# A routed attention and feed-forward kernel: the low part of x's rows moved to VectorE, four products run without their mask, statements and DMAs in a new order

## Chip, cores and metric

The kernel runs on one core of a Trainium2 chip. The metric is the time of one execution on the device, in microseconds, as the median of several runs. A profile is one further execution, recorded by the hardware profiler; its span goes from its first to its last instruction.

## What is computed

For each of 64 sequences of 128 rows and 512 columns the reference pools the rows with attention weights (a hidden layer with tanh, a score per row, a mask by the sequence's kind, softmax), routes each pooled row to some of 8 experts, and runs causal attention over batches of 128 rows' queries, keys and values; the output goes through the experts' output matrices and is added to x. Cut to what matters:

```python
p = softmax(where(mask, scores, NEG_INF))            # scores = tanh(x @ W1 + b1) @ v
x = einsum('bjl,bld->bjd', p, hidden) / cnt          # pooled rows
logits = xn @ sn - sigmoid(gates)                    # xn, sn: unit rows, unit columns
m = chosen experts (all with logits > 0, else the two best)
q = einsum('tc,ecd,te->td', x, q_proj, m)            # k, v in the same way
attn_out = softmax(causal(q k^T / sqrt(D))) v
final = einsum('td,edc,te->tc', attn_out, o_proj, m * routing_weights)
out = x_in + final
```

The kernel takes a pair of sequences as two tiles of 128 rows each, and one tile attends to itself.

## The kernel before

**Tiles and halves.** Matrix operands are held as a sum of two fp16 halves, high and low, so that each product is three matmuls per block of 128 columns: high by high, high by low, low by high. A high half is made on ScalarE as a scaled copy, a low half on VectorE as scaled input minus high half. For the rows of x the low half x_lo is made on GpSimd (`rows_low`, L442): first x times 16 into x_scaled (L444), then the difference with x_hi (L448).

**The pipeline.** There are 32 pairs. Work is cut into slots; in one slot each of five stages works at another pair: S_ (transposes and hidden layer, L1013 to L1035), F (pooling and router, one pair behind), Q (the products of a tile with the chosen experts' query, key and value weights, two behind), A_ (attention, three behind) and O (output products, four behind). Six slots are written out, 26 run in a loop, two at a time, and four more are written out. Each engine has a function `slot` that lists its statements in order; engines wait for each other by semaphores alone. So the order in `slot` is the order in which each engine works, and a waiting statement holds all behind it.

**TensorE** (L1174): a product q(i) of `qkv_expert` (L1085) is i = 8 t + e for tile t and expert e: 12 matmuls of 384 columns if any row of the tile has chosen the expert, by a branch on bits read from memory (`load_bits`, L1079), and a short matmul with zeros in any case. o(j) of `out_expert` is the same for the output matrices. The bits come from `count_tokens` (L1072) and VectorE's `find_bits`. All product banks are set to zero once, in `squares_of_columns` (L1005).

**VectorE** (L924): `take_expert` adds a product, weighted, to qkv and so frees its bank. The router is a chain of small statements (class Router, L818): differences (diff, L875), comparisons (beats, L883), gates, two_best, set_mask, keep_mask. `max_front` and `max_attention` precede the exponentials on ScalarE; `weighted_low` makes ao_lo; `add_x` adds the output to x. In the first slots `weight_low(e)` (L711) makes the low half of weight e, with ScalarE's `weight_high(e)` (L486) before it, and `router_columns` (L696) the unit columns of the router, which wait for GpSimd's root of the column sums (`first_norms`, L416).

**GpSimd** (L465) per slot: kinds of the next pair, two weighings of the attention output (`weigh`, L433, 128 x 1024 each), sums of squares, the size of the pooled rows, and `rows_low`.

**SP** (L353) issues all DMAs in one queue: the load of x two pairs ahead, which waits for x_lo (x_split), the second load of x for the output (xo_sb), the broadcast load of the routing weights (wide_weight), which `weigh` waits for, the store of the next pair's weights with a wait until it has landed, and the two output stores. Raw expert weights go through four buffers, so that weight e is loaded when the low half of weight e - 4 is made; the output matrices are loaded in the slot of the first Q.

The order on TensorE around the change:

```python
q(0)
run(transpose_p1, F)
run(transpose_qk, A_)
q(1)
...
run(scores, S_)
if is_first(S_):
    squares_of_columns()
o(8)
run(count_tokens, F)
```

Of the kernel before, what the change touches and what calls it, by code (L numbers as in the profile page):

```python
# [35 lines left out]
def routed_ffn_kernel(nc: bass.Bass, x, itok, W1, b1, v, sim, gates, wq, wk, wv, wo, out):  # L36
# [20 lines left out]
    SL = SP_ * SW  # L57
    SA = 256.0
# [11 lines left out]
    with ctx:  # L70
# [16 lines left out]
        scale_x = sb("scale_x", [P, 1])  # L87
# [44 lines left out]
        x_scaled = sb("x_scaled", [P, 2, C])  # L132
# [121 lines left out]
        x_was_scaled = sem("x_was_scaled")  # L254
# [78 lines left out]
        def _(sp):  # L333
# [19 lines left out]
            def slot(S_, F, Q, A_, O):  # L353
                ahead = S_.back(-2) if S_ is not None else None
                if ahead is not None and not (isinstance(ahead.n, int) and ahead.n >= PAIRS):
                    sp.wait_ge(x_split, S_.done)
                    sp.dma_start(x_sb[:, ahead.slot, :, :], rows(x, ahead)).then_inc(x_in[ahead.slot], 16)
                if is_first(Q):
                    for e in range(E):
                        sp.dma_start(wo_raw[:, e, :], wo[e, :, :]).then_inc(wo_in, 16)  # L360
                if A_ is not None:
                    after(sp, y_stored[A_.slot], 32 * A_.turn)
                    sp.dma_start(xo_sb[:, A_.slot, :, :], rows(x, A_)).then_inc(xo_in[A_.slot], 16)
                if A_ is not None:
                    after(sp, ao_e_ready[1], A_.before)
                    sp.dma_start(wide_weight[:].rearrange("p t e s -> p (t e s)"),
                                 weight_rows[A_.slot:A_.slot + 1, :, :].rearrange("o r s -> o (r s)").broadcast_to([P, 2 * E * S]))\
                      .then_inc(wide_in, 16)
                if Q is not None:
                    done, stored = kept(Q.done), kept(16 * Q.done)  # L370
                    sp.wait_ge(weightT_copied, done)
                    sp.dma_start(weight_rows[Q.slot, :, :], weightT[:]).then_inc(rows_stored, 16)
                    sp.wait_ge(rows_stored, stored)
                if O is not None:
                    for t in range(2):
                        sp.wait_ge(y_ready[t], O.done)
                        sp.dma_start(out[bass.ds(O.n * 2 + t, 1), :, :].rearrange("o s c -> (o s) c"),
                                     xo_sb[:, O.slot, t, :]).then_inc(y_stored[O.slot], 16)
# [6 lines left out]
        def _(pool):  # L385
# [16 lines left out]
            link(pool.memset(scale_x[:], SX))  # L402
# [62 lines left out]
            def slot(S_, F, Q, A_, O):  # L465
                if S_ is not None:
                    kinds_of_pair(S_)
                    if is_first(S_):
                        first_norms()
                if O is not None:  # L470
                    weigh(O, 0)
                    weigh(O, 1)
                if F is not None:
                    sum_of_squares(F)
                    size_of_pooled(F)
                if S_ is not None:
                    rows_low(S_)
# [4 lines left out]
        def _(act):  # L482
# [41 lines left out]
            def take_first(Q, t):  # L524
                act.wait_ge(expert_ready[t * E], Q.done)
                act.activation(qkv[:, Q.slot, t, :], product_banks[t * E], ACT.Copy,  # L526
                               scale=mask_share[:, Q.slot, t, 0:1]).then_inc(taken[t * E], 1)
# [60 lines left out]
            def slot(S_, F, Q, A_, O):  # L588
# [3 lines left out]

                out_weights_high(A_, 0)
                run(take_first, Q, 0)
# [5 lines left out]
                if is_first(Q):  # L600
                    weight_high(4)
                run(exp_attention, A_)
                run(pooled_high, F, 0)
                run(pooled_high, F, 1)
                run(weighted_high, O, 1)
                if is_first(Q):
                    weight_high(5)
                if is_first(S_):
                    act.wait_ge(b1_in, 16)
                run(copy_p2, A_)  # L610
                if is_first(Q):
                    weight_high(6)
                run(copy_weights, Q, A_)
                if is_first(Q):
                    weight_high(7)
                if S_ is not None and not is_first(S_):
                    blocked_positions(S_)
# [13 lines left out]
                out_weights_high(A_, 4)  # L631
                if is_first(S_):
                    blocked_positions(S_)
                run(exp_front, S_)
                if is_first(F):
                    weight_high(3)
                out_weights_high(A_, 6)
# [4 lines left out]
        def _(dve):  # L642
# [281 lines left out]
            def slot(S_, F, Q, A_, O):  # L924
# [12 lines left out]
                run(max_attention, A_)  # L937
                run(take_expert, Q, 0, 1)
                route(Router.inverse_sums)
                if is_first(F):  # L940
                    shares_of_all()
                    sums_of_columns()
                    weight_low(0)
                route(Router.shares)
                if is_first(Q):
                    weight_low(4)
                run(pooled_low, F, 0)
                run(take_expert, Q, 0, 2)
                run(pooled_low, F, 1)
                run(take_expert, Q, 0, 3)  # L950
                out_weights_low(A_, 0)
                if is_first(F):
                    router_columns()
                    weight_low(1)
                if is_first(Q):
                    weight_low(5)
                run(weighted_low, O, 0)
                if is_first(Q):
                    weight_low(6)
                run(factors, A_)  # L960
# [3 lines left out]
                route(Router.norms, Router.guard_norms, Router.inverse_norms)  # L964
                run(take_expert, Q, 0, 6)
                if is_first(Q):
                    weight_low(7)
                route(Router.logit_scales, Router.scale_logits)
                run(x_low, S_)
                route(Router.logits)  # L970
# [8 lines left out]
                out_weights_low(A_, 2)  # L979
                route(Router.two_best)  # L980
# [269 lines left out]
```

## Time and profile before

| | us |
|---|---|
| median of 3 runs (1206.78 to 1208.73) | 1207.18 |
| the profiled execution's own time | 1207.36 |
| its span | 1205.5 |
| TensorE busy in the span | 1126.9 (93%) |
| VectorE busy | 764.7 (63%) |
| ScalarE busy | 410.5 (34%) |
| GpSimd busy | 391.0 (32%) |

The mean granted TensorE clock of the profiled execution is 0.979 of the full rate. In the views, PE is TensorE, PEld its weight load, DVE VectorE, ACT ScalarE, POOL GpSimd, SP SyncE; L12 is line 12 of the kernel before. Names lack their numbers, so ps_qkv stands for two banks. An arrow to the left in a name reads "made from"; behind idle time it reads "ended by". Busy time counts an instruction from start to end, also while it is held. Matmuls overlap, so their durations are longer than the distance of their starts.

### The profile page before, as it was taken

How to read it: one execution, taken by the hardware profiler on the slowest of the kernel's cores; microseconds unless marked ns; L12 is line 12 of the kernel's file. 1: busy time of each engine (PE TensorE's matmuls, PEld its weight loads, DVE VectorE, ACT ScalarE, POOL GpSimd, SP SyncE). 2: the span in 40 equal slices, each digit the busy share in tenths (PEclk: the TensorE clock that was granted, in tenths of full speed). 3: DMA queues.
4: the chain of work that ended last, by engine and by line, in shares of the span. 5: the costliest groups of instructions: out<-in, count | busy, mean ns of one | idle time of the engine just before them, and what ended most of it. 6: DMA issues, size and time to landing. Idle time of an engine off the chain costs nothing.

```text
span 1205.5 us, 23836 instructions
## 1 busy us (share of the span) xinstructions
PE 1126.9 (93%) x8157; PEld 717.0 (59%) x8157; DVE 764.7 (63%) x1807; ACT 410.5 (34%) x975; POOL 391.0 (32%) x356
## 2 busy tenths in 40 slices
PE   3689998999999989899999999999999999989997
PEld 2456665655665656566666666665666666655553
DVE  2867667677556776685775766655654667576542
ACT  3544333343322343343432333322432233332012
POOL 3323332333233323332332333323232323423111
PEclk9799999999999999899999999999999999989998
DMA  6321222112222222022222221122202221211012
GB/s 176 114 89 71 88 80 73 49 67 88 85 87 87 79 79 86 18 93 81 87 87 87 87 79 44 52 87 79 79 17 87 87 73 62 91 70 60 21 71 97
DMA packets 47746, 93.34 MB, mean 77 GB/s; under 512 B 4704, under 2 KB 18016, under 8 KB 43616
## 3 DMA queue, kind: packets, MB, share of 16 engines
q1 hardware_dynamic: 47712, 92.87, 21.9%
q8 instruction: 24, 0.39, 0.1%
q14 instruction: 10, 0.08, 0.0%
HBM read 75.81 MB, written 17.04 MB: 77 GB/s over the span
## 4 chain that ended last, share of the span: by engine, by line
PE 82%; DVE 8%; ACT 3%; issue 3%; POOL 1%; DMA 1%; SPq 1%; DVEq 0%; POOLq 0%
PE ps_out L1169 16%; PE ps_qkv L1109 9%; PE ps_qkv L1110 8%; PE ps_qkv L1111 8%; PE ps_out L1109 6%; PE ps_out L1110 6%; PE ps_out L1111 6%; PE ps_tall L1109 2%; PE ps_tall L1018 2%; PE ps_tall L1110 2%; PE ps_tall L1111 2%; PE ps_front L1028 2%; PE ps_attn L1128 2%; DVE qkv L737 1%; DVE beats L883 1%
## 5 line engine op out<-in xcount | busy, mean ns | idle before, releaser
L438 POOL TENSOR_TENSOR ao_e<-wide_weight,aoT 128x1024 f32<-128x1024 f32 x64 | 151.5, 2386 | 287.0 <-DMA wide_weight<-weight_rows 244.6
L1109 PE MATMUL ps_qkv<-w_hi,pool_hl 128*128 128x384 f16 x676 | 221.6, 328 | 4.6 <-DVE qkv L737 3.7
L1110 PE MATMUL ps_qkv<-w_lo,pool_hl 128*128 128x384 f16 x676 | 221.7, 328 | 0.0
L1111 PE MATMUL ps_qkv<-w_hi,pool_hl 128*128 128x384 f16 x676 | 221.7, 328 | 0.0
L737 DVE SCALAR_TENSOR_TENSOR qkv<-ps_qkv,mask_share,qkv 128x384 f32<-128x384 f32 x224 | 137.2, 612 | 72.0 <-PE ps_qkv L1112 71.7
L737 DVE SCALAR_TENSOR_TENSOR qkv<-ps_out,mask_share,qkv 128x384 f32<-128x384 f32 x160 | 98.2, 614 | 91.6 <-PE ps_out L1112 91.4
L1109 PE MATMUL ps_out<-w_hi,pool_hl 128*128 128x384 f16 x448 | 147.2, 329 | 1.7 <-DVE w_lo L713 1.7
L1111 PE MATMUL ps_out<-w_hi,pool_hl 128*128 128x384 f16 x448 | 147.4, 329 | 0.0
L1110 PE MATMUL ps_out<-w_lo,pool_hl 128*128 128x384 f16 x448 | 147.3, 329 | 0.0
L454 POOL TENSOR_TENSOR sq_half<-pool_sq 128x256 f32<-128x256 f32 x64 | 47.1, 737 | 280.4 <-ACT pool_sq L577 280.4
L526 ACT ACTIVATE qkv<-ps_qkv,mask_share 128x384 f32<-128x384 f32 x64 | 37.2, 581 | 291.3 <-PE ps_qkv L1112 291.2
L1169 PE MATMUL ps_out<-wo_hi,ao_lo 128*128 128x512 f16 x322 | 124.0, 385 | 0.0
L1169 PE MATMUL ps_out<-wo_lo,ao_hi 128*128 128x512 f16 x322 | 123.7, 384 | 0.0
L1169 PE MATMUL ps_out<-wo_hi,ao_hi 128*128 128x512 f16 x309 | 119.0, 385 | 2.3 <-issue 2.0
L444 POOL TENSOR_TENSOR x_scaled<-x_sb,scale_x 128x1024 f32<-128x1024 f32 x32 | 60.6, 1894 | 107.2 <-ACT x_hi L505 107.2
L1109 PEld LDWEIGHTS ps_qkv<-w_hi,pool_hl 128*128 128x128 f16 x676 | 66.4, 98 | 47.3 <-issue 7.4
L1111 PEld LDWEIGHTS ps_qkv<-w_hi,pool_hl 128*128 128x128 f16 x676 | 66.4, 98 | 44.7 <-issue 1.3
L1110 PEld LDWEIGHTS ps_qkv<-w_lo,pool_hl 128*128 128x128 f16 x676 | 66.3, 98 | 34.7 <-issue 1.0
L797 DVE TENSOR_TENSOR ao_lo<-ao_e,ao_hi 128x1024 f16<-128x1024 f32 x64 | 83.0, 1298 | 0.5 <-ACT ao_hi L582 0.5
L582 ACT ACTIVATE ao_hi<-ao_e 128x1024 f16<-128x1024 f32 x64 | 68.0, 1062 | 9.5 <-PE ps_out L1171 9.5
L766 DVE SCALAR_TENSOR_TENSOR pool_hl<-ps_tall,pool_hl 128x512 f16<-128x512 f32 x64 | 43.9, 686 | 42.3 <-ACT pool_sq L577 42.3
L448 POOL TENSOR_TENSOR x_lo<-x_scaled,x_hi 128x1024 f16<-128x1024 f32 x32 | 68.1, 2127 | 2.5
(181 smaller groups left out, 2285.5 us busy)
## 6 DMA issues: line engine op xcount, KB each, us to landing
wide_weight<-weight_rows SPq DMA_DIRECT2D x32, 1024.0 KB, 7.3
x_sb<-in_x_dram SPq DMA_DIRECT2D x32, 512.0 KB, 3.4
xo_sb<-in_x_dram SPq DMA_DIRECT2D x32, 512.0 KB, 4.8
out_dram<-xo_sb SPq DMA_DIRECT2D x64, 256.0 KB, 2.0
w_raw<-in_L_ffn_q_proj_dram SPq DMA_DIRECT2D x8, 256.0 KB, 4.2
w_raw<-in_L_ffn_k_proj_dram SPq DMA_DIRECT2D x8, 256.0 KB, 4.7
w_raw<-in_L_ffn_v_proj_dram SPq DMA_DIRECT2D x8, 256.0 KB, 5.2
wo_raw<-in_L_ffn_o_proj_dram SPq DMA_DIRECT2D x8, 256.0 KB, 4.5
```

The source lines that it names most:

```text
L438: pool.tensor_tensor(out=ao_e[:, t, :, :], in0=wide_weight[:, t, :, :], in1=aoT[:, t:t + 1, :].broadcast_to([P, E, S]), op=ALU.mult)\
L444: pool.tensor_tensor(out=x_scaled[:], in0=x_sb[:, F.slot, :, :], in1=scale_x[:].rearrange("p (a b) -> p a b", a=1).broadcast_to([P, 2, C]) ...
L448: pool.tensor_tensor(out=x_lo[:], in0=x_scaled[:], in1=x_hi[:], op=ALU.subtract).then_inc(x_split, 1)
L454: pool.tensor_tensor(out=sq_half[:, t, :, :], in0=pool_sq[:, t, 0:2, :], in1=pool_sq[:, t, 2:4, :], op=ALU.add).then_inc(sq_halved[t], 1)
L582: act.activation(ao_hi[:, t, :, :], ao_e[:, t, :, :], ACT.Copy).then_inc(ao_hi_ready[t], 1)
L737: dve.scalar_tensor_tensor(out=qkv[:, Q.slot, t, :], in0=product_banks[i], scalar=mask_share[:, Q.slot, t, e:e + 1], in1=qkv[:, Q.slot, t, :],
L766: dve.scalar_tensor_tensor(out=pool_hl[:, F.slot, t, 1, :], in0=ps_tall[t][:].rearrange("p c s -> p (c s)"), scalar=SP_ / SX, in1=pool_hl[ ...
L797: dve.tensor_tensor(out=ao_lo[:, t, :, :], in0=ao_e[:, t, :, :], in1=ao_hi[:, t, :, :], op=ALU.subtract).then_inc(ao_split[t], 1)
L1109: pe.matmul(psum, hi[:, c, :], w_hi[:, e, c, :], start=(c == 0), stop=False)
L1110: pe.matmul(psum, hi[:, c, :], w_lo[:, e, c, :], start=False, stop=False)
L1111: pe.matmul(psum, lo[:, c, :], w_hi[:, e, c, :], start=False, stop=(c == NC - 1))
L1169: pe.matmul(psum, a, b[:, e, :], start=False, stop=False)
```

## The change

- GpSimd's `rows_low` goes; a function of the same name on VectorE makes x_lo in one statement. GpSimd's `weigh` now stands ahead of the kinds.
- Products 0 to 3 of the first tile are run by `first_products` a slot earlier, without the branch and without a look at the bits; q(0) to q(3) are skipped in the first Q slot. The mask's factor is still applied when they are taken.
- The column sums are copied in the first slot, so that GpSimd's root of them starts there; the low half of weight 0 is made there too.
- The statements of TensorE, VectorE and ScalarE are put in another order, and so are SP's DMAs.

The diff, cut to its core, first SP's queue, GpSimd and the new statement of VectorE:

```diff
+    GUESSED = 4
...
             def slot(S_, F, Q, A_, O):
...
+                run(load_out_weights, Q)
+                if S_ is not None:
+                    load_x(S_, s_done)
                 if A_ is not None:
-                    after(sp, y_stored[A_.slot], 32 * A_.turn)
-                    sp.dma_start(xo_sb[:, A_.slot, :, :], rows(x, A_)).then_inc(xo_in[A_.slot], 16)
+                    widen_weights(A_, a_before)
+                if O is not None:
+                    store_out(O, 0, o_done)
+                if Q is not None:
+                    store_weights(Q, q_done, q_stored)
                 if A_ is not None:
...
+                    load_x_again(A_, a_turn)
                 if O is not None:
...
+                    store_out(O, 1, o_done)
...
-            def rows_low(F):
-                pool.wait_ge(x_hi_ready, F.done)
-                pool.tensor_tensor(out=x_scaled[:], in0=x_sb[:, F.slot, :, :],
-                                   in1=scale_x[:].rearrange("p (a b) -> p a b", a=1).broadcast_to([P, 2, C]),
-                                   op=ALU.mult).then_inc(x_was_scaled, 1)
-                pool.wait_ge(x_was_scaled, F.done)
-                pool.tensor_tensor(out=x_lo[:], in0=x_scaled[:], in1=x_hi[:], op=ALU.subtract).then_inc(x_split, 1)
...
+            def rows_low(F):
+                dve.wait_ge(x_hi_ready, F.done)
+                dve.scalar_tensor_tensor(out=x_lo[:], in0=x_sb[:, F.slot, :, :], scalar=SX, in1=x_hi[:], op0=ALU.mult,
+                                         op1=ALU.subtract).then_inc(x_split, 1)
...
```

The order of ScalarE:

```diff
+                run(take_first, Q, 0)
                 out_weights_high(A_, 0)
-                run(take_first, Q, 0)
...
+                run(pooled_high, F, 0)
                 run(exp_attention, A_)
-                run(pooled_high, F, 0)
                 run(pooled_high, F, 1)
+                run(copy_p2, A_)
                 run(weighted_high, O, 1)
...
                 run(copy_weights, Q, A_)
+                if S_ is not None and not is_first(S_):
+                    blocked_positions(S_)
                 if is_first(Q):
                     weight_high(7)
...
                 run(copy_ao, A_)
+                run(take_first, Q, 1)
                 out_weights_high(A_, 2)
-                run(take_first, Q, 1)
-                run(tanh, S_)
                 run(exp_router, F)
...
                     blocked_positions(S_)
+                run(tanh, S_)
                 run(exp_front, S_)
...
```

The order of VectorE:

```diff
+                if is_first(F):
+                    weight_low(1)
+                out_weights_low(A_, 0)
                 run(take_expert, Q, 0, 3)
...
+                if is_first(F):
+                    router_columns()
...
                 run(x_low, S_)
-                route(Router.logits)
+                route(Router.differences)
...
                 run(take_expert, Q, 0, 7)
-                route(Router.differences, Router.comparisons)
+                route(Router.comparisons)
                 run(weighted_low, O, 1)
                 run(take_expert, Q, 1, 1)
+                run(rows_low, S_)
+                out_weights_low(A_, 2)
                 route(Router.gates)
...
                 run(add_x, O, 0)
-                route(Router.set_mask, Router.keep_mask, Router.sum_weights)
+                route(Router.two_best, Router.set_mask, Router.keep_mask)
                 run(take_expert, Q, 1, 2)
+                route(Router.sum_weights)
+                if is_first(S_):
+                    weight_low(0)
                 run(find_bits, F)
                 run(max_front, S_)
+                if is_first(S_):
+                    sums_of_columns()
...
```

TensorE, with the new function:

```diff
+            def first_products(e):
+                pe.wait_ge(w_split, e + 1)
+                hi, lo = (pool_hl[:, 0, 0, k, :].rearrange("p (c s) -> p c s", c=NC) for k in range(2))
+                for c in range(NC):
+                    pe.matmul(product_banks[e], hi[:, c, :], w_hi[:, e, c, :], start=(c == 0), stop=False)
+                    pe.matmul(product_banks[e], hi[:, c, :], w_lo[:, e, c, :], start=False, stop=False)
+                    last = pe.matmul(product_banks[e], lo[:, c, :], w_hi[:, e, c, :], start=False, stop=(c == NC - 1))
+                last.then_inc(expert_ready[e], 1)
...
+                        if is_first(Q) and i < GUESSED:
+                            continue
...
+                run(transpose_p1, F)
                 q(0)
-                run(transpose_p1, F)
...
                 run(transpose_x, S_)
+                if is_first(F):
+                    first_products(0)
                 q(7)
                 o(0, 1, 2, 3)
                 q(8)
-                o(4, 5, 6, 7)
+                o(4)
                 q(9)
+                o(5, 6, 7)
                 run(hidden, S_)
                 q(10, 11)
+                o(8, 9)
                 run(scores, S_)
+                run(count_tokens, F)
+                if is_first(F):
+                    first_products(1)
+                if is_first(F):
+                    first_products(2)
+                o(10)
+                if is_first(F):
+                    first_products(3)
                 if is_first(S_):
                     squares_of_columns()
-                o(8)
-                run(count_tokens, F)
-                o(9)
                 q(12)
...
```

## Rows read from the trace of the kernel before

**Rows 1.** Windows: stage, length, busy (count) of PE, PEld, DVE, ACT, POOL, PEclk, DMA share, GB/s.

```profile
0.00:120.00 120.00, 85.63 (x617) 58.30 (x618) 77.25 (x189) 52.22 (x106) 39.72 (x67) 0.93 0.36 113
120.00:1100.00 980.00, 946.92 (x6964) 605.37 (x6963) 642.75 (x1530) 339.03 (x829) 334.22 (x279) 0.99 0.21 74
```

**Rows 2.** Timeline of TensorE, start: start us, us, engine line operation [idle before, releaser].

```profile
27.61 0.29 PE L1050 MATMUL ps_tall<-p1T_hi,x_hi 128*128 128x128 f16 x1 [10.26 <-POOL x_lo L448]
...
47.72 0.53 PE L1109 MATMUL ps_qkv<-w_hi,pool_hl 128*128 128x384 f16 x1
...
51.42 0.17 PE L1112 MATMUL ps_qkv<-zeros 128*128 128x2 f16 x1
...
67.20 0.33 PE L1109 MATMUL ps_out<-w_hi,pool_hl 128*128 128x384 f16 x1 [1.72 <-DVE w_lo L713]
```

**Rows 3.** Waits of TensorE from 120 to 1100: us in total, times, longest.

```profile
PE ps_attn L1142 <- ACT p2T L551: 8.8, 7, 2.7
PE ps_qkv L1112 <- DVE qkv L737: 6.9, 5, 3.1
PE ps_front L1074 <- DVE mask L907: 4.2, 7, 2.2
...
PE ps_qkv L1109 <- DVE qkv L737: 1.7, 3, 0.7
```

**Rows 4.** One line's instructions, VectorE: count, duration ns min/median/max, first and last start.

```profile
L883 DVE TENSOR_TENSOR beats<-diff,tie x32: 291/2091/2095, 39.7 to 1126.3; 128x128 f32<-128x128 f32 x32
...
L875 DVE TENSOR_TENSOR diff<-logit x32: 281/1139/1876, 39.3 to 1125.9; 128x128 f32<-128x128 f32 x32
...
L721 DVE SCALAR_TENSOR_TENSOR wo_lo<-wo_raw,wo_hi x4: 1210/1318/2096, 89.5 to 112.1; 128x1024 f16<-128x1024 f32 x4
```

**Rows 5.** Timeline of one loop slot, GpSimd and VectorE.

```profile
297.48 2.12 POOL L448 TENSOR_TENSOR x_lo<-x_scaled,x_hi 128x1024 f16<-128x1024 f32 x1
...
297.66 2.09 DVE L883 TENSOR_TENSOR beats<-diff,tie 128x128 f32<-128x128 f32 x1
```

**Rows 6.** Timeline of VectorE and ScalarE, start.

```profile
17.81 0.42 DVE L760 TENSOR_TENSOR p1T_lo<-ps_front,p1T_hi 128x256 f16<-128x256 f32 x1 [2.69 <-ACT p1T_hi L556]
...
31.51 0.69 DVE L766 SCALAR_TENSOR_TENSOR pool_hl<-ps_tall,pool_hl 128x512 f16<-128x512 f32 x1 [0.59 <-ACT pool_sq L577]
...
34.20 0.17 DVE L709 TENSOR_SCALAR sig<-sig 128x8 f32<-128x8 f32 x1
...
13.28 0.68 ACT L520 ACTIVATE block_pos<-dist_sq,kind 128x128 f32<-128x128 f32 x2
```

**Rows 7.** One line's instructions: the low and the high half of a weight.

```profile
L713 DVE SCALAR_TENSOR_TENSOR w_lo<-w_raw,w_hi x8: 1748/1750/1759, 20.2 to 65.2; 128x1536 f16<-128x1536 f32 x8
...
L488 ACT ACTIVATE w_hi<-w_raw x8: 1466/1476/1506, 10.9 to 62.0; 128x1536 f16<-128x1536 f32 x8
```

**Rows 8.** Waits of TensorE from 0 to 120.

```profile
PE ps_front L1028 <- DVE xT_lo L728: 3.0, 2, 1.5
...
PE ps_attn L1128 <- ACT qkT L509: 1.2, 1, 1.2
PE ps_front L1074 <- DVE mask L907: 0.9, 1, 0.9
```

**Rows 9.** Timeline of GpSimd and ScalarE in two loop slots: weighing, then ao_hi.

```profile
247.75 4.67 POOL L438 TENSOR_TENSOR ao_e<-wide_weight,aoT 128x1024 f32<-128x1024 f32 x2 [9.93 <-DMA wide_weight<-weight_rows]
...
250.25 1.06 ACT L582 ACTIVATE ao_hi<-ao_e 128x1024 f16<-128x1024 f32 x1
...
308.70 4.66 POOL L438 TENSOR_TENSOR ao_e<-wide_weight,aoT 128x1024 f32<-128x1024 f32 x2 [8.90 <-DMA wide_weight<-weight_rows]
...
319.07 1.06 ACT L582 ACTIVATE ao_hi<-ao_e 128x1024 f16<-128x1024 f32 x1
```

**Rows 10.** Windows of 6 us with a granted clock under 1.00, loop: first and last of nine.

```profile
270.00:276.00 6.00, 3.77 (x14) 1.67 (x15) 5.79 (x20) 1.09 (x5) 0.00 (x0) 0.76 0.85 264
...
1068.00:1074.00 6.00, 6.00 (x59) 4.46 (x58) 3.13 (x7) 2.87 (x7) 0.00 (x0) 0.96 0.24 73
```

More of the change, by code:

```diff
@@ L351, in kept, with load_x, load_out_weights @@
                 return value if isinstance(value, int) else sp.snap(value)
[L353 to L356, printed above, removed]
+            def load_x(S_, done):
+                ahead = S_.back(-2)
+                if not (isinstance(ahead.n, int) and ahead.n >= PAIRS):
+                    sp.wait_ge(x_split, done)
                     sp.dma_start(x_sb[:, ahead.slot, :, :], rows(x, ahead)).then_inc(x_in[ahead.slot], 16)
+            def load_out_weights(Q):
                 if is_first(Q):
@@ L369, in slot, with load_x_again @@
[L369 to L373, printed above, removed]
+            def load_x_again(A_, stored):
+                after(sp, y_stored[A_.slot], stored)
+                sp.dma_start(xo_sb[:, A_.slot, :, :], rows(x, A_)).then_inc(xo_in[A_.slot], 16)
@@ new lines, in store_weights, with widen_weights @@
+            def store_weights(Q, done, stored):
+                sp.wait_ge(weightT_copied, done)
+                sp.dma_start(weight_rows[Q.slot, :, :], weightT[:]).then_inc(rows_stored, 16)
+                sp.wait_ge(rows_stored, stored)
+            def widen_weights(A_, weighed):
+                after(sp, ao_e_ready[1], weighed)
+                sp.dma_start(wide_weight[:].rearrange("p t e s -> p (t e s)"),
+                             weight_rows[A_.slot:A_.slot + 1, :, :].rearrange("o r s -> o (r s)")
+                             .broadcast_to([P, 2 * E * S])).then_inc(wide_in, 16)
@@ new lines, in store_out, with slot, run @@
+            def store_out(O, t, done):
+                sp.wait_ge(y_ready[t], done)
+                sp.dma_start(out[bass.ds(O.n * 2 + t, 1), :, :].rearrange("o s c -> (o s) c"),
+                             xo_sb[:, O.slot, t, :]).then_inc(y_stored[O.slot], 16)
+            def slot(S_, F, Q, A_, O):
+                def run(step, pair, *more):
+                    if pair is not None:
+                        step(pair, *more)
+                s_done, q_done, q_stored, a_before, a_turn, o_done = (
+                    None if p is None else kept(value(p)) for p, value in (
+                        (S_, lambda p: p.done), (Q, lambda p: p.done), (Q, lambda p: 16 * p.done),
+                        (A_, lambda p: p.before), (A_, lambda p: 32 * p.turn), (O, lambda p: p.done)))
+                run(load_out_weights, Q)
+                if S_ is not None:
+                    load_x(S_, s_done)
+                if A_ is not None:
+                    widen_weights(A_, a_before)
[3 more added lines that the diff above has]
+                    store_weights(Q, q_done, q_stored)
+                if A_ is not None:
+                    load_x_again(A_, a_turn)
@@ L374, in slot @@
                 if O is not None:
[L375 to L378, printed above, removed]
+                    store_out(O, 1, o_done)
             slots(slot, sp, LAPS - 1)
@@ L465, in slot @@
             def slot(S_, F, Q, A_, O):
+                if O is not None:
+                    weigh(O, 0)
+                    weigh(O, 1)
                 if S_ is not None:
@@ L524, in take_first @@
             def take_first(Q, t):
+                if is_first(Q) and t == 0:
+                    act.wait_ge(bits_ready, 1)
                 act.wait_ge(expert_ready[t * E], Q.done)
@@ L607, in slot @@
                     weight_high(5)
+                if is_first(Q):
+                    weight_high(6)
                 if is_first(S_):
                     act.wait_ge(b1_in, 16)
[L610 to L612 removed]
                 run(copy_weights, Q, A_)
+                if S_ is not None and not is_first(S_):
+                    blocked_positions(S_)
                 if is_first(Q):
                     weight_high(7)
[L616 to L617 removed]
                 run(x_high, S_)
```

66 lines of the change are left out of this document (25 added, 41 removed).

## Prediction, made before the changed kernel ran

> **What bounds the kernel now.** I read the granted clock and the busy time by stage first, then TensorE's waits in each stage, then the engine that each wait names. The start, 120 us long, leaves TensorE 34.4 us without a matmul, and the loop leaves it 33.1 us in 980 [rows 1]. So the loop is bounded by TensorE's own work, which the change does not touch: what can be won there is the idle time and what the clock loses behind it. In the start one wait stands out: the pooling of the first pair starts at 27.6 after a wait of 10.3 us for x_lo [rows 2]. In the loop the waits are small and many: for the product banks that VectorE empties (6.9 and 1.7), for the mask (4.2), for the copy of p2 (8.8) [rows 3]. The first three lead to VectorE, and there to two router statements of 128 elements, beats and diff: at their shortest they take 0.29 and 0.28 us, in the median slot 2.09 and 1.14 [rows 4]. The row beside it tells why: beats starts at 297.66 while GpSimd's x_lo runs from 297.48, and both end within 0.2 us [rows 5]. VectorE is held by the GpSimd statement that the change takes away.
>
> **The start.** The low half of x for the first pair is now made on VectorE behind the column squares, some 11 us into the span. What then ends last is p1: its low half was ready at 18.2 [rows 6]. Four block-position statements, 1.3 us in all, now stand ahead of tanh [rows 6], so pooling starts near 19.5, 8.1 earlier than 27.6. The second pooled low half ended at 32.2, 4.6 behind the pooling's start, so now near 24.1; the low part of weight 1 (1.75) [rows 7] now stands in front of the router columns, which took from 32.2 to 34.4 [rows 6]. The router products start at about 28.1 where they started behind 34.4: 6.3 won.
>
> In the same slot TensorE now runs product 0 of the first tile. At the clock of this part of the start a product takes 3.7 us (47.72 to 51.42) [rows 2], and 1.9 at the full one, half as long. Product 0 is an addition, since the kernel before skips it: only a short zero matmul stands there. It fills the 1.5 us in which TensorE waited for xT_lo [rows 8], and pushes the hidden layer by 2.2. On the other side the router of this slot loses its GpSimd holds, of up to 1.8 us each [rows 4]; I count 1.3, as VectorE also takes over x_lo (below) and the hidden layer becomes the late side. So the bits of the first tile are ready 6.3 - 2.2 + 1.3 = 5.4 earlier, near 40.
>
> Products 1 to 3 then run before the bits are needed, at 3.7 each if the clock is still low and 1.9 if not; products 2 and 3 wait for their low weights, which end near 42.7 and 45.2. That takes them out of the next slot, but there the weights take their place: each of weights 4 to 7 costs 1.48 on ScalarE, then 1.75 on VectorE [rows 7], in order with the pooled halves. Following them: low weight 4 near 51.6, low weight 5 near 55.9, and for weight 7, which ScalarE now makes behind the weight copy and the block positions (1.3), near 63.3. Product 7 started at 67.20 after a wait of 1.72 for the same thing [rows 2]. So of 5.4 only 3.9 are left there. In the slot behind, the output weights are loaded earlier, and ScalarE no longer holds the attention copy behind them; I count 2.0 for TensorE's two waits there, 1.2 for qkT and 0.9 for the mask [rows 8]. Start: -5.9.
>
> **The loop, VectorE.** Two GpSimd statements per pair go. In the median slot that frees VectorE (2.09 - 0.29) + (1.14 - 0.28) = 2.66. The new statement has two inputs and 1024 elements like wo_lo, whose shortest run is 1.21 and longest 2.10 [rows 4]. That is the nearest row, and I take 1.21; it is paid in every slot, so 1.45 per slot are left. It stands between take 1 of the second tile and the gates, so 1.21 goes into the chain to the mask. The waits that hang on VectorE sum to 6.9 + 1.7 + 4.2 = 12.8 [rows 3]. Bounds: a gain of 12.8 if all go; a loss of 0.4 per slot, some 11 us, if in the slots whose statements were held only once (0.86) the 1.21 is paid in full. I take three quarters, 9.5: the output products 5 to 7 and 8, 9 now lie between product 9 and the count as cover.
>
> **The copy of p2** goes ahead of the second ao_hi (1.06 [rows 9] in ScalarE's order), which stands in front of it in most of the seven waits of together 8.8. The transposes and the copy themselves keep their part of each; bounds are 0 and the 7 x 1.06 = 7.4 that ao_hi takes, and I take 4.5. Exp of the attention now stands behind the two statements of the first pooled half, about as long as that ao_hi; its cover is the rest of pooling and products 2 to 4, and it costs where all three are skipped. Exp of the router now stands ahead of tanh, so tanh waits for the gates: covered by products 10, 11 and outputs 8, 9. The transposes of p1 stand ahead of product 0, behind exp. Bounds for the three: 0, and 1.1 in each of 28 slots, 31; the slots with all cover skipped are few, so 1.5.
>
> **The clock.** In nine 6 us stretches of the loop the granted clock is under 1.00 [rows 10]; the shares missing sum to 11.9 us at full rate. They are five dips, each behind one of the longer waits. Bounds: none goes, or 11.9. Three of the five follow waits that I count as gone: 5.5.
>
> **SP's queue.** It now issues the load of the wide weights right behind x, without the x reload between, and then stores output 0, weight rows, the x reload and output 1. What waits for the wide load is GpSimd's weighing and then ScalarE's ao_hi. In one slot the first weighing ends at 250.1 and ao_hi starts at 250.25: no slack; in another there are 8 us (311.1 to 319.07) [rows 9]. x_lo will come some 2 us later than from GpSimd in short slots, as it waits for product 9, and the load gains back the issue and the transfer of the reload in front of it. Bounds: 0, and 2 in half of the 28 slots, 28; I take 1.0 in all, since most slots have slack. Block positions and kinds, GpSimd's moved statement, have over 10 us until they are used: nothing.
>
> The last slots keep their waits; I count nothing. Loop: -9.5 - 4.5 + 1.5 - 5.5 + 1.0 = -17.0. **Sum:** -22.9 from 1207.4, the profiled execution's own time (0.2 over the median): 1184.5, rounded to 1184.
>
> **Rivals.** *Everything goes* (0.15): the idle of VectorE's and p2's waits (21.6), all dips (11.9) and a start in which the clock rises during product 0, since TensorE would work without a break from 28 on; this halves the 3.7 and brings 3 more. For it: few waits are left over. Against it: ao_lo, unchanged, also holds the router. 1207.4 - 5.9 - 3 - 28 = 1170.
> *The weights eat the start* (0.12): product 7 waits until 67 as before, since ScalarE's order for weights 4 to 7 is what counts, and dips move instead of going: 1207.4 - 2 - 9.5 = 1196. For it: the wait at 67.20 [rows 2]. The unmasked products would then have done nothing.
> *x_lo is held in its turn* (0.05): if GpSimd's weighing ran when VectorE makes x_lo, it would take 2.10 as wo_lo did [rows 4] and free only 0.56 per slot; half of the 9.5 is lost, two dips stay: about 1193. Against it: the load that the weighing needs is issued behind x_lo, so they can meet only where no x is left to load, in the last two loop slots. The Trainium skill (SBUF — State Buffer, Who interferes with whom) says that a VectorE instruction with two SBUF inputs contends with a GpSimd instruction that reads SBUF, that the later one is blocked until the other is done, and that the order of issue decides; [rows 5] agrees for the router statements, and by the rule alone the new statement would be as exposed as they were.
> *Slower* (0.08): x_lo, now behind product 9 and take 1 in VectorE's order, comes so late that wide weights, weighing and ao_hi slip, and ScalarE stops in front of pooled halves and exp. With a slip of 6 us and slacks from 0 to 8 [rows 9], about half of the 28 slots pay some 3 us: 40, hence 1207.4 - 22.9 + 40 = 1224. It decides from a slip of about 5 us, where these stalls outgrow the gain. Against it: GpSimd's x_lo also had to wait, for ScalarE's high half, and then ran two statements, the second of 2.12 [rows 5].
> *No change* (0.05): gains and new waits cancel, 1207.
>
> **How the numbers follow.** My forecast has the remaining 0.55 and spans 1174 to 1194. Over 0.2% (2.4 us, about what a measurement of this kernel can tell) faster are the forecast and three rivals: 0.55 + 0.15 + 0.12 + 0.05 = 0.87; same 0.05, slower 0.08. The range leaves out the slower case, no change and the outer part of the best case: 1168 to 1200.
>
> **What would show it.** Right: pooling starts near 19.5 and product 7 near 63; beats and diff at 0.3 in nearly every slot; x_lo on VectorE at 1.21; TensorE's waits for VectorE's takes and the mask down from 12.8 to about 3; fewer dips. Wrong: x_lo at 2.1; waits of ScalarE for ao_e, or of TensorE for h_sb or p1, of over 5 us in sum; product 7 still at 67.

## The result, and the profile after

The changed kernel takes 1168.42 us (median of 4 runs, 1165.64 to 1174.19), the kernel before beside it 1206.98; the ratio is 0.9684, 95% interval 0.9656 to 0.9711. The profiled execution is the longest of the four: 1174.19, span 1172.3, so 33.2 less span than before, of the 38.6 by which the medians differ; the steps below are read from these two executions, and the other 5.4 stand in no trace. The forecast of 1184 was 16 too high; the measured time lies at the low end of the range, outside the likeliest case's own (1174 to 1194) and next to the rival that gave 1170.

I cut the trace at the same places of the work as [rows 1]: 4.8 earlier at the front, 29.5 earlier at the back, where the last tanh now starts at 1062.41 and before at 1091.87. The start of the third tanh and of the last, first before, then after:

```profile
72.70 0.47 ACT L531 ACTIVATE h_sb<-ps_front,b_sb 128x256 f32<-128x256 f32 x1 [2.71 <-PE ps_front L1028]
...
1091.87 0.47 ACT L531 ACTIVATE h_sb<-ps_front,b_sb 128x256 f32<-128x256 f32 x1 [5.34 <-PE ps_front L1028]
```

```profile
67.92 0.46 ACT L547 ACTIVATE h_sb<-ps_front,b_sb 128x256 f32<-128x256 f32 x1
...
1062.41 0.47 ACT L547 ACTIVATE h_sb<-ps_front,b_sb 128x256 f32<-128x256 f32 x1
```

The windows (columns as in [rows 1]):

```profile
0.00:115.20 115.20, 86.67 (x625) 58.88 (x626) 74.06 (x194) 52.83 (x106) 26.45 (x59) 0.99 0.39 118
115.20:1070.50 955.30, 937.85 (x6974) 605.53 (x6973) 593.18 (x1557) 339.34 (x829) 220.03 (x221) 0.99 0.22 76
1070.50:1172.30 101.80, 92.67 (x570) 52.44 (x568) 44.11 (x88) 19.35 (x41) 17.32 (x11) 0.95 0.19 71
```

The start is 4.8 shorter, the loop 24.7, the end 3.7. In the loop TensorE's idle time falls from 33.1 to 17.5, and its busy time by 9.1 for the same work. Most of that is the clock: summed over windows of 5 us, the missing shares of the granted clock are 5.1 us where they were 11.9, so 6.8 of the 9.1. What is left of the waits in the loop (TensorE; total, times, longest), against [rows 3]:

```profile
PE ps_attn L1171 <- ACT p L553: 4.1, 4, 1.1
PE ps_attn L1178 <- ACT p2T L567: 2.5, 4, 0.8
PE ps_attn L1164 <- ACT qkT L523: 2.1, 3, 0.7
...
PE ps_front L1088 <- DVE pool_hl L787: 0.7, 1, 0.7
...
PE ps_front L1061 <- ACT h_sb L547: 0.3, 1, 0.3
PE ps_front L1100 <- DVE mask L928: 0.2, 1, 0.2
```

Two further waits of the kernel before, for tanh (h_sb) and for p, the attention's exponentials:

```profile
PE ps_front L1035 <- ACT h_sb L531: 2.4, 5, 0.5
...
PE ps_attn L1135 <- ACT p L537: 0.6, 2, 0.3
```

The waits for the takes, in which VectorE empties a product bank (6.9 and 1.7), are off the list, the one for the mask fell from 4.2 to 0.2, the one for p2 from 8.8 to 2.5; the one for p grew from 0.6 to 4.1. The statements that GpSimd held, one line each (count, ns min/median/max), against [rows 4]:

```profile
L904 DVE TENSOR_TENSOR beats<-diff,tie x32: 279/282/2008, 34.2 to 1095.3; 128x128 f32<-128x128 f32 x32
L896 DVE TENSOR_TENSOR diff<-logit x32: 280/282/293, 33.8 to 1094.5; 128x128 f32<-128x128 f32 x32
...
L710 DVE SCALAR_TENSOR_TENSOR x_lo<-x_sb,x_hi x32: 1212/1216/3060, 10.2 to 1059.7; 128x1024 f16<-128x1024 f32 x32
```

The start, from the timeline of TensorE:

```profile
20.28 0.26 PE L1076 MATMUL ps_tall<-p1T_hi,x_hi 128*128 128x128 f16 x1 [1.02 <-DVE p1T_lo L781]
...
29.00 0.56 PE L1088 MATMUL ps_front<-ones,sq_sum 128*128 128x1 f32 x2 [6.00 <-DVE sig L730]
...
32.01 0.53 PE L1146 MATMUL ps_qkv<-w_hi,pool_hl 128*128 128x384 f16 x1
32.33 0.53 PE L1147 MATMUL ps_qkv<-w_lo,pool_hl 128*128 128x384 f16 x1
...
38.26 0.32 PE L1146 MATMUL ps_qkv<-w_hi,pool_hl 128*128 128x384 f16 x1
38.42 0.32 PE L1147 MATMUL ps_qkv<-w_lo,pool_hl 128*128 128x384 f16 x1
...
61.68 0.33 PE L1135 MATMUL ps_out<-w_hi,pool_hl 128*128 128x384 f16 x1 [1.81 <-DVE w_lo L734]
```

Pooling starts at 20.28, the router products at 29.00, behind 6.00 us for the columns; product 0 runs from 32.01 with matmuls 0.32 apart, half the rate, up to its last two (3.65 in all, to 35.66), product 1 from 38.26 with 0.16; product 7 stands at 61.68 and still waits 1.81 for its weight.

### The profile page after: what moved, and what is told of

It reads as the page before. It is cut to its first block, busy times and chain, and to the rows that moved or that the text cites. A ratio compares the mean times of both kernels' runs of the same rounds, so it can differ in the third digit from the quotient of the medians.

```text
span 1172.3 us, 23797 instructions
## 1 busy us (share of the span) xinstructions
PE 1117.2 (95%) x8165; PEld 716.8 (61%) x8165; DVE 711.3 (61%) x1839; ACT 411.5 (35%) x975; POOL 263.8 (23%) x291
## 4 chain that ended last, share of the span: by engine, by line
PE 90%; DVE 4%; ACT 2%; issue 2%; DMA 1%; SPq 0%; POOL 0%; DVEq 0%; POOLq 0%
PE ps_out L1205 18%; PE ps_qkv L1135 9%; PE ps_qkv L1137 9%; PE ps_qkv L1136 9%; PE ps_out L1135 6%; PE ps_out L1137 6%; PE ps_out L1136 6%; PE ps_front L1054 3%; PE ps_tall L1044 2%; PE ps_tall L1135 2%; PE ps_tall L1136 2%; PE ps_tall L1137 2%; PE ps_attn L1164 2%; PE ps_attn L1157 1%; PE ps_out L1201 1%
## 5 line engine op out<-in xcount | busy, mean ns | idle before, releaser
L1135 PE MATMUL ps_qkv<-w_hi,pool_hl 128*128 128x384 f16 x672 | 218.9, 326 | 3.9 <-DVE w_lo L734 3.2
L1137 PE MATMUL ps_qkv<-w_hi,pool_hl 128*128 128x384 f16 x672 | 219.0, 326 | 0.0
L1136 PE MATMUL ps_qkv<-w_lo,pool_hl 128*128 128x384 f16 x672 | 218.9, 326 | 0.0
L1135 PE MATMUL ps_out<-w_hi,pool_hl 128*128 128x384 f16 x440 | 144.4, 328 | 1.8 <-DVE w_lo L734 1.8
L1137 PE MATMUL ps_out<-w_hi,pool_hl 128*128 128x384 f16 x440 | 144.7, 329 | 0.0
L1136 PE MATMUL ps_out<-w_lo,pool_hl 128*128 128x384 f16 x440 | 144.7, 329 | 0.0
L818 DVE TENSOR_TENSOR ao_lo<-ao_e,ao_hi 128x1024 f16<-128x1024 f32 x64 | 78.7, 1230 | 1.6 <-ACT ao_hi L598 1.6
L826 DVE SCALAR_TENSOR_TENSOR xo_sb<-ps_out,factor,xo_sb 128x512 f32<-128x512 f32 x64 | 47.8, 747 | 32.2 <-PE ps_out L1207 26.3
L561 ACT ACTIVATE p<-s,m 128x128 f32<-128x128 f32 x64 | 25.2, 394 | 111.5 <-DVE m L777 111.5
L758 DVE SCALAR_TENSOR_TENSOR qkv<-ps_tall,mask_share,qkv 128x384 f32<-128x384 f32 x64 | 39.5, 618 | 40.0 <-PE ps_tall L1138 39.1
```

The costliest lines, as they stand in the source:

```text
L758: dve.scalar_tensor_tensor(out=qkv[:, Q.slot, t, :], in0=product_banks[i], scalar=mask_share[:, Q.slot, t, e:e + 1], in1=qkv[:, Q.slot, t, :],
L818: dve.tensor_tensor(out=ao_lo[:, t, :, :], in0=ao_e[:, t, :, :], in1=ao_hi[:, t, :, :], op=ALU.subtract).then_inc(ao_split[t], 1)
L826: dve.scalar_tensor_tensor(out=xo_sb[:, O.slot, t, :], in0=ps_out[t][:], scalar=factor[:, O.slot, t:t + 1], in1=xo_sb[:, O.slot, t, :], op ...
L1135: pe.matmul(psum, hi[:, c, :], w_hi[:, e, c, :], start=(c == 0), stop=False)
L1136: pe.matmul(psum, hi[:, c, :], w_lo[:, e, c, :], start=False, stop=False)
L1137: pe.matmul(psum, lo[:, c, :], w_hi[:, e, c, :], start=False, stop=(c == NC - 1))
```

## Experiments

Each kernel was compared with the kernel before; one hundredth of a ratio is 12.1 us. "Undo" starts from the changed kernel (0.9684).

| run | ratio | 95% interval |
|---|---|---|
| x_lo moved alone, on the kernel before | 0.9937 | 0.9912 to 0.9962 |
| undo: x_lo on GpSimd | 0.9822 | 0.9802 to 0.9842 |
| x_lo made twice | 0.9821 | 0.9804 to 0.9839 |
| undo: early products | 0.9688 | 0.9665 to 0.9711 |
| new start | 0.9660 | 0.9643 to 0.9677 |
| undo: order of the outputs | 0.9894 | 0.9877 to 0.9912 |
| the same, and tanh first | 0.9874 | 0.9846 to 0.9903 |
| undo: tanh first | 0.9685 | 0.9660 to 0.9710 |
| undo: copy of p2 behind ao_hi | 0.9703 | 0.9682 to 0.9725 |
| copy of p2 ahead, alone, on the kernel before | 0.9999 | 0.9981 to 1.0016 |
| new start, and exp ahead of the pooled half | 0.9824 | 0.9799 to 0.9849 |
| undo: SP's order | 0.9712 | 0.9689 to 0.9734 |

**x_lo.** Moved alone (kernel before, all orders kept):

```diff
 run(take_expert, Q, 1, 1)
+run(rows_low, S_)          # VectorE
-if S_ is not None:
-    rows_low(S_)           # GpSimd
```

> The kernel before with one edit: x_lo is made by one VectorE statement behind take 1 of the second tile, and GpSimd's two statements are gone; every order stays. My theory, that GpSimd's statements held VectorE: diff and beats at 0.28 in nearly every slot, TensorE's waits for the takes and the mask down from 12.8 to below 5, pooling of the first pair 4 to 8 us earlier, so 12 to 18 us under the kernel before (ratio 0.985 to 0.990). Rival, that the orders bring the gain: the start gains at most 3, the 1.21 per slot eats the rest, ratio 0.997 to 1.000.

It won 7.6, less than my theory said. The hold is gone as expected (beats 291 ns in minimum and median), and the start takes all of the gain: the third tanh came 8.35 earlier, at 64.35. The loop won nothing: the last tanh came only 3.3 earlier (1088.62), so between the two the profiled execution lost 5.1. TensorE's waits there:

```profile
PE ps_attn L1134 <- ACT p2T L537: 8.8, 7, 2.7
PE ps_front L1066 <- DVE mask L898: 8.6, 11, 1.5
PE ps_front L1027 <- ACT h_sb L517: 4.6, 9, 0.5
```

The waits for the takes (8.6 in sum) went, and the one for the mask came up from 4.2 to 8.6, the one for tanh from 2.4 to 4.6: the 1.21 us stand in the chain to the mask, and there they cost what they saved.

The other way round, GpSimd's two statements put back into the changed kernel:

```diff
-run(rows_low, S_)          # VectorE
+if S_ is not None:
+    rows_low(S_)           # GpSimd, end of the slot
```

> The changed kernel with x_lo made by GpSimd's two statements again, at the end of GpSimd's slot; all orders stay changed. My theory: beats at 2.1 in the median slot again, waits for takes and mask back above 8, first pooling near 24 or later, 15 to 22 us slower than the changed kernel (ratio to before 0.980 to 0.988). Rival, the orders: the start loses some 5, the loop at most 3, so 3 to 8 slower (0.971 to 0.975).

16.7 slower than the changed kernel, in my theory's interval. The profiled executions differ by 13.7: 4.6 of it lie ahead of the third tanh (72.48; the first pooling starts at 23.22, where I had said 24 or later), 8.9 between the third and the last. In the loop the takes' wait is back, and beats is held, in the median for 0.85:

```profile
PE ps_qkv L1146 <- DVE qkv L767: 6.1, 5, 2.8
```

```profile
L913 DVE TENSOR_TENSOR beats<-diff,tie x32: 279/1135/1681, 37.1 to 1108.8; 128x128 f32<-128x128 f32 x32
```

The mask's wait stayed at 0.8, though: with the takes (6.1 and 0.8) that makes 7.7, where I expected over 8. So x_lo is worth 7.6 without the orders and 16.7 with them.

VectorE's statement made twice:

```diff
+dve.scalar_tensor_tensor(out=x_spare[:], in0=x_sb[:, F.slot, :, :], scalar=SX, in1=x_hi[:],
+                         op0=ALU.mult, op1=ALU.subtract)
 dve.scalar_tensor_tensor(out=x_lo[:], in0=x_sb[:, F.slot, :, :], scalar=SX, in1=x_hi[:],
                          op0=ALU.mult, op1=ALU.subtract).then_inc(x_split, 1)
```

> The changed kernel with VectorE's x_lo statement issued twice, first into a tile that nothing reads: 1.21 us more on VectorE in every slot, in the chain to the mask. If the orders left slack in that chain, under 2 us slower. If x_lo lies on the path in the short slots, TensorE's wait for the mask and for tanh grows by up to 1.21 in some ten slots: 5 to 12 us slower. If VectorE bounds the loop, 25 or more.

16.5 slower, between the cases I had named: about 0.5 of each 1.21 over 32 slots. In the loop the waits for tanh (0.3 to 2.9) and for the mask (0.2 to 1.6) grow, many and short:

```profile
PE ps_front L1064 <- ACT h_sb L548: 2.9, 7, 0.9
...
PE ps_front L1103 <- DVE mask L931: 1.6, 8, 0.2
```

The two waits grow by 4.0 together, of the 12.1 by which the profiled execution is longer between the third and the last tanh; the rest has no name. The orders leave room in the chain for one x_lo, not for two.

**The start.** Without the early products:

```diff
-    GUESSED = 4
+    GUESSED = 0
-                if is_first(F):
-                    first_products(0)
...
```

> The changed kernel without the four early products: all products of the first tile run in the first Q slot behind the bits, as in the kernel before. By my forecast the low weights set the end of that slot, so the early products are worth 0 to 2 us. Rival: the early products keep TensorE at work while the router is computed, and with them gone the granted clock falls to half from some 33 us to the next long stretch of products, as before; then 4 to 9 us slower than the changed kernel, with matmuls of 384 columns 0.32 apart between 45 and 50 us.

No difference that the runs can show. The rival was right that the clock is low for longer: product 0, now from 40.22 on, has its matmuls 0.32 apart up to 42.75 (granted 0.69 from 40 to 45), where the changed kernel's product 1 has them 0.16 apart at 38.26. It was wrong that this costs: the third tanh came at 65.68, with the early products at 67.92. Without product 0 the second pair's hidden layer is earlier, and product 7 waits for the same weight:

```profile
59.45 0.33 PE L1135 MATMUL ps_out<-w_hi,pool_hl 128*128 128x384 f16 x1 [1.81 <-DVE w_lo L734]
```

So I tried the two waits that were left, for the columns and for weight 7, also without the early products:

```diff
 # VectorE
-if is_first(F):
-    weight_low(1)
...
 if is_first(F):
     router_columns()
+    weight_low(1)
...
 if is_first(Q):
     weight_low(6)
+    weight_low(7)
...
-if is_first(Q):
-    weight_low(7)
 # ScalarE
 if is_first(Q):
     weight_high(6)
+    weight_high(7)
...
-if is_first(Q):
-    weight_high(7)
```

> The changed kernel without the early products, with the router columns ahead of the low half of weight 1, and with both halves of weight 7 right behind those of weight 6. The run without early products had the second pair's tanh at 36.1 and the third's at 65.7, TensorE's wait for the columns at 6.0 and for weight 7 at 1.8. Theory, that VectorE's order of weights and columns sets the pace of the start: wait for the columns 4.5 or less, no wait for weight 7, third tanh near 62.5; 3 to 5 us under the changed kernel in the start, so a ratio of 0.964 to 0.967. Rival: the wait moves to the next low half or to ScalarE, and the third tanh stays above 65.

The theory held in the start: the wait for the columns is 4.2, none for weight 7 is listed, the third tanh stands at 62.80, 5.1 ahead of the changed kernel. The profiled execution is 6.8 shorter, the median (1166.88) 1.5, and the intervals overlap: a gain of the start is shown by the trace, a shorter time is not. The two figures agree: the changed kernel's profiled execution lies 5.8 above its median, this one's (1167.35) 0.5, and 6.8 - 5.8 + 0.5 is 1.5.

**The outputs between.** TensorE's output products where they stood before:

```diff
-o(4)
-q(9)
-o(5, 6, 7)
+o(4, 5, 6, 7)
+q(9)
 run(hidden, S_)
 q(10, 11)
-o(8, 9)
 run(scores, S_)
+o(8)
 run(count_tokens, F)
...
```

> The changed kernel with TensorE's output products where they stood before: 4 to 7 ahead of product 9, 8 ahead of the count, 9 behind it, and the rest as before. Theory from the run with x_lo moved alone, where the takes' waits went but the mask's grew to 8.6: the outputs between hidden layer, scores and count are the cover of VectorE's chain to the mask, which x_lo made longer; without them TensorE's wait for the mask is back at 6 or more and its wait for tanh above 2, so 8 to 14 us slower than the changed kernel (ratio to before 0.975 to 0.980). Rival, that VectorE's and ScalarE's new orders alone shorten that chain: at most 2 us slower.

25 slower, more than expected: of the edits undone one by one, this costs most. The wait that came is tanh's, 12.6 of the 18.5 that the profiled execution lost between the third and the last tanh; the wait for the mask, which I had expected at 6 or more, came in a further run, with tanh ahead of the router's exp as before:

```diff
+run(tanh, S_)
 run(exp_router, F)
-run(tanh, S_)
```

> The run with TensorE's old output order, and tanh ahead of the router's exp as well. Theory A, that the outputs moved behind the hidden layer are needed because tanh now waits for the gates: TensorE's wait for tanh falls from 12.9 to under 4, the wait for the mask stays under 3, and the ratio to before goes from 0.989 to 0.980 or less. Theory B, that they cover VectorE's chain to the mask itself, which x_lo lengthened: the wait only moves, mask at 7 or more, ratio 0.985 to 0.990.

The first line is TensorE's longest wait in the loop with the old output order, the other two with tanh first as well:

```profile
PE ps_front L1061 <- ACT h_sb L547: 12.9, 11, 1.3
```

```profile
PE ps_front L1100 <- DVE mask L928: 7.2, 11, 0.9
PE ps_front L1061 <- ACT h_sb L547: 5.1, 10, 0.5
```

Theory B: the wait moves (7.2 + 5.1 = 12.3), the ratio stays. The outputs cover VectorE's chain to the gates and the mask, whoever stands at its end. With them in place, tanh's order alone (the same two lines, on the changed kernel) makes no difference:

> The changed kernel with tanh ahead of the router's exp again, as before. My forecast: the new order costs nothing, since products 10 and 11 and outputs 8 and 9 cover it, so within 2 us of the changed kernel either way. Rival, from the run with the old output order, where TensorE's wait for tanh was 12.9: tanh behind the router's exp costs in slots with little cover, and with it ahead the kernel is 2 to 4 faster.

Ratio 0.9685; the loop's waits are those of the changed kernel.

**ScalarE's order.** The copy of p2 behind the second ao_hi again, and the copy ahead as the only edit of the kernel before:

```diff
-run(copy_p2, A_)
 run(weighted_high, O, 1)
+run(copy_p2, A_)
```

> The changed kernel with the copy of p2 behind ScalarE's second ao_hi again. My forecast's term: 4.5 slower, TensorE's wait for p2T back from 2.5 to 6 or more. Rival, that other orders had already taken that wait: no more than 1 slower.

> The kernel before with one edit: ScalarE copies p2 ahead of the second ao_hi. My forecast's term: TensorE's wait for p2T down from 8.8 to some 4, 4.5 us under the kernel before (ratio 0.996). From the run that put the copy back, where the wait rose by only 2.3: other edits share in that wait, and alone the copy brings 2 to 3 (ratio 0.998), the rest of the 8.8 staying. Rival: the wait moves to what stands behind ao_hi, ratio 1.000 or more.

Put back, it comes out 2.3 slower, and TensorE's wait for p2T rises by as much, to 4.8; but the intervals overlap, so a cost is not shown. Alone it wins nothing. The wait for p2T fell by 5.3 there, to 3.5, and another of 3.2 came, for the sums of squares of the pooled rows:

```profile
PE ps_attn L1142 <- ACT p2T L551: 3.5, 4, 1.8
PE ps_front L1062 <- POOL sq_sum L457: 3.2, 6, 0.5
```

That wait decided the last of these runs, exp ahead of the first pooled half (on the kernel with the new start):

```diff
+run(exp_attention, A_)
 run(pooled_high, F, 0)
-run(exp_attention, A_)
 run(pooled_high, F, 1)
```

> The run with the start in a new order (no early products, columns ahead of weight 1, weight 7 behind weight 6), and exp of the attention ahead of the first pooled half again. TensorE's wait for p, 4.1 in four places, falls to about 0.6 as before. If nothing takes its place, 3 us under the run with the new start (ratio 0.963 to 0.964); if the pooled halves come late instead, their wait grows from 0.7 to 3 or more and the ratio stays near 0.966.

0.9824 against 0.9660: 19.8 slower, where I expected 3 faster or nothing (12.4 in the profiled executions, of which this run's is the fastest of six). The wait for p fell to 0.7 as said. But:

```profile
PE ps_front L1085 <- POOL sq_sum L473: 10.1, 12, 1.6
```

The timeline of one such slot, and of the same slot with the new start alone:

```profile
446.62 1.21 DVE L817 TENSOR_TENSOR ao_lo<-ao_e,ao_hi 128x1024 f16<-128x1024 f32 x1
446.66 1.49 POOL L473 TENSOR_TENSOR sq_sum<-sq_half 128x128 f32<-128x128 f32 x1
448.20 0.38 PE L1085 MATMUL ps_front<-ones,sq_sum 128*128 128x1 f32 x2 [1.53 <-POOL sq_sum L473]
```

```profile
443.04 0.46 POOL L473 TENSOR_TENSOR sq_sum<-sq_half 128x128 f32<-128x128 f32 x1
443.32 1.25 DVE L817 TENSOR_TENSOR ao_lo<-ao_e,ao_hi 128x1024 f16<-128x1024 f32 x1
```

With exp first the second pooled half, and with it the squares, come some 0.6 later behind the pooling (the last sum starts 3.64 behind its end, not 3.06); then VectorE's ao_lo starts 0.04 ahead of GpSimd's last sum and holds it for 1.03. Together they make the wait of 1.5. The sum is held like this in 24 of the 32 slots, and TensorE waits in 12. In the order of the change the sum is first; it runs at its shortest, and ao_lo takes 0.04 more. The hold works in both directions, and the start of one statement decides who pays.

**SP's order.**

```diff
-widen_weights(A_, a_before)
...
+load_x_again(A_, a_turn)
+widen_weights(A_, a_before)
...
```

> The changed kernel with SP's DMAs in the order of before. My forecast's term was a cost of 1.0 for the new order, so 0 to 1 us faster with the old one. Rival: the early wide load matters, and with the x reload ahead of it the weighing, then ao_hi and ScalarE's order behind it come later, so 3 us slower or more, with waits of TensorE for p or p2T above 8 in sum.

3.4 slower by the ratio, with overlapping intervals, and the profiled execution is 0.7 shorter: a cost is not shown. The five longest of the loop's waits are the same to a tenth. What came back is in the start, a wait of the attention products for ScalarE's qkT. The output weights are loaded some 21 us later there (from 67.3 on, against 46.4), but that this brings the wait is not shown:

```profile
PE ps_attn L1162 <- ACT qkT L521: 1.8, 1, 1.8
```

## Why the prediction was right and where it was wrong

Direction and main cause held: VectorE was held by GpSimd's x_lo, and freeing it, with cover for the longer chain, is what the loop's gain rests on. The size did not: 1184 was forecast, and that the time lies within 1168 to 1200, by 0.4, is luck. By the steps, in us of the profiled execution:

| step | forecast | measured |
|---|---|---|
| start | -5.9 | -4.8 |
| loop: waits that hang on VectorE | -9.5 | -12.6 |
| loop: wait for p2 | -4.5 | -6.3 |
| loop: new waits | +1.5 | +2.1 (p +3.5, tanh -2.1, pooled half +0.7) |
| loop: clock | -5.5 | -6.8 by the granted clock |
| loop: SP and weighing | +1.0 | 0: no such wait |
| end | 0 | -3.7 |

The loop's terms sum to -23.6 of the 24.7; 1.1 has no name.

- *The start.* Pooling at 20.28 (said 19.5), router products at 29.00 (28.1), product 0 at half the rate (said 3.7), product 7 at 61.68 (63.3). That weights take the place of the products that were run early was right, and it goes further than I said: the early products are worth nothing that a run shows. The start's waits for qkT (1.2) and the mask (0.9) went, as said; with SP's order undone, the one for qkT is back at 1.8.
- *VectorE's three quarters* was the mis-sized term: all but 0.2 of the 12.8 went. The reason given, outputs as cover, was the right one; the runs price it at 25, and without all the new orders x_lo wins nothing in the loop.
- *The copy of p2* was wrong as a term of its own. Its wait fell by 6.3 where 4.5 was forecast, but the copy alone wins nothing, as a wait for sq_sum comes up, and undone it gives back 2.3 at most of that wait. So the 4.5 is near by luck.
- *Exp behind the first pooled half* was the step with the wrong sign. I listed it among the new waits, for a cost. It does bring the wait for p, 3.5; and it keeps the squares ahead of VectorE's ao_lo, and without that the kernel is 19.8 slower, though p's wait is gone.
- *The clock*: 5.5 forecast, 6.8 measured, and three of the five dips are gone, as said. That is near by chance: with the same waits another profile lacks only 1.7 us, which would have made 10.2.
- *The end*: I counted nothing where 3.7 went. The run with x_lo on GpSimd and the new orders has 110.1 us from the last tanh to the end, the changed kernel 109.9, the kernel before 113.6: it is the orders.
- *The rivals.* "Everything goes" had the time nearly right, but by a slip: its terms, 21.6 and 11.9, make 33.5 where its sum takes 28, and with 33.5 it stands for 1165, not 1170. Of its reasons the VectorE waits came true, but neither all dips nor the 3 us in the start, as the clock rises only with product 0's last matmuls (35.5); and it had not counted the end. Of "the weights eat the start" the cause is right, its product 7 at 67 is not. "x_lo is held in its turn" happened just where it could: in two slots at the end of the loop, one of which is

```profile
1028.77 2.35 POOL L462 TENSOR_TENSOR ao_e<-wide_weight,aoT 128x1024 f32<-128x1024 f32 x1 [1.43 <-DVE ao_lo L818]
```

```profile
1029.14 3.06 DVE L710 SCALAR_TENSOR_TENSOR x_lo<-x_sb,x_hi 128x1024 f16<-128x1024 f32 x1
```

The Trainium skill (SBUF — State Buffer, Who interferes with whom) says that the order of issue decides which of the two is blocked, and that either can be. The runs agree: here VectorE's x_lo, started 0.37 behind, took 3.06 for 1.21; in the slot with exp first GpSimd's sum, started 0.04 behind, took 1.49 for 0.46.

What stays open: the dips of the granted clock in the loop differ between profiles of kernels whose loops wait alike (5.1 us missing in the changed kernel, 1.7 without the early products), which is as much as some of these effects. Three runs whose loops wait like the changed kernel's have a clearly earlier third tanh (by 2.2 without the early products, 4.1 with tanh first, 5.1 with the new start), and none is faster beyond its interval. VectorE's new order and GpSimd's were not undone by themselves, so what each brings is not shown.

## What to carry to other kernels

Undoing single edits costs 16.7 (x_lo), 25 (outputs) and 19.8 (exp, on the kernel with the new start), far more together than the 38 they bring. They hold each other up: in the runs, where one wait went, the next came up. So price a set of edits by which wait is late next with all the others in place, and don't add up what each takes off its own wait. Where two engines hold each other, try the order in which the short one starts first: here 0.04 us of order cost the short one 1.03 in each of 24 slots, and TensorE waited in 12 of them.

## What was not expected of the hardware

In the first 35 us of the changed kernel's profile the granted clock is given as 1.00, while the matmuls run at half the rate: 0.32 apart for 384 columns at 32.01, against 0.16 at 38.26, and the window around them reads

```profile
30.00:33.00 3.00, 3.00 (x21) 2.43 (x22) 1.73 (x9) 1.35 (x3) 0.86 (x2) 1.00 0.17 50
```

The trace has no record of the clock there. Its first record, at the full clock, starts at 35.45, and that is where the distance of the matmuls falls from 0.32 to 0.17:

```profile
35.21 0.45 PE L1147 MATMUL ps_qkv<-w_lo,pool_hl 128*128 128x384 f16 x1
35.49 0.33 PE L1148 MATMUL ps_qkv<-w_hi,pool_hl 128*128 128x384 f16 x1
35.66 0.27 PE L1054 MATMUL ps_front<-xT_hi,W_hi 128*128 128x256 f16 x1
```

With the new start it is the same: the first record starts at 42.35, and the distance falls from 0.32 to 0.17 at 42.34. The view counts a stretch without a record as 1.00, so a 1.00 ahead of the first record is no measurement, and the 0.99 of the whole start and the mean clock of the profile are too high by it. The Trainium skill (TensorE: Matmul & The Clock Gate, Seeing it yourself) warns that the recorded events of this clock have been seen to be unreliable. This trace shows none that is wrong, only the lack of one; there the distance of the matmuls is what tells the clock.
